# Second graph attention network: the order of scores, evictions and block turns on VectorE and TensorE

**Trace summary.** The page is one execution under the profiler, slowest core; times in us unless marked ns, Lnnn a source line. Parts: engine busy times, 40 slices in busy tenths (PEclk is TensorE's granted clock), DMA queues, the critical chain, the costliest instruction groups (busy, mean ns, idle before and its releaser), DMA issues.

```text
span 1409.3 us, 24136 instructions
## 1 busy us (share of the span) xinstructions
PE 1324.7 (94%) x10060; PEld 1141.2 (81%) x10060; DVE 970.9 (69%) x1712; ACT 775.6 (55%) x1261; POOL 200.3 (14%) x101
## 2 busy tenths in 40 slices
PE   9999999999999989978799999789999999999798
PEld 8999533699743579878788999769899999988796
DVE  8745777745677778776677677777677767767555
ACT  3445888545788646555545554544445554436354
POOL 0210676200387400001001000001000000000100
PEclk9999999999999999999899999899999999998999
DMA  9356364135354234055143453063455555223200
GB/s 362 103 192 183 117 202 124 61 126 184 124 168 129 56 119 157 1 206 192 52 183 132 169 172 121 23 247 135 140 197 169 171 195 179 96 115 144 79 1 23
DMA packets 31118, 195.59 MB, mean 139 GB/s; under 512 B 4241, under 2 KB 4369, under 8 KB 15010
## 3 DMA queue, kind: packets, MB, share of 16 engines
q1 hardware_dynamic: 31010, 194.05, 40.5%
HBM read 183.81 MB, written 3.93 MB: 133 GB/s over the span
## 4 chain that ended last, share of the span: by engine, by line
PE 73%; DVE 16%; ACT 6%; POOL 3%; issue 2%; DMA 0%; DVEq 0%; SPq 0%; ACTq 0%
PE PS L358 56%; PE PS L979 6%; PE PS L988 5%; DVE WL L301 3%; PE PS L363 3%; POOL WK L1174 2%; PE PS L619 2%; POOL WL L308 1%; ACT WH L294 1%; DVE SM L535 1%; DVE WK L1849 1%; ACT WK L1824 1%; DVE WK L1854 1%; DVE GS L485 1%; ACT GS L481 1%
## 5 line engine op out<-in xcount | busy, mean ns | idle before, releaser
L301 DVE TENSOR_TENSOR WL<-w,WH 128x768 fp32r<-128x768 f32 x373 | 354.8, 963 | 190.3 <-ACT WH L294 187.6
L294 ACT ACTIVATE WH<-w 128x768 fp32r<-128x768 f32 x381 | 315.4, 840 | 248.3 <-PE PS L358 234.6
L358 PE MATMUL PS<-XS,WH 128*128 128x256 f32 x2292 | 417.5, 285 | 14.2 <-DVE XS L485 7.1
L358 PEld LDWEIGHTS PS<-XS,WH 128*128 128x128 f32 x2292 | 355.8, 190 | 18.5 <-issue 11.1
L358 PE MATMUL PS<-XS,WL 128*128 128x256 f32 x1146 | 324.7, 283 | 0.0
L358 PEld LDWEIGHTS PS<-XS,WL 128*128 128x128 f32 x1146 | 217.8, 190 | 0.0
L1112 DVE TENSOR_TENSOR WK<-PS,WK 128x1024 f32<-128x1024 f32 x128 | 156.7, 1224 | 55.4 <-ACT PS L1056 54.4
L1174 POOL TENSOR_TENSOR WK<-WK 128x1024 f32<-128x1024 f32 x64 | 152.6, 2387 | 207.7 <-ACT WK L1053 207.7
L358 PE MATMUL PS<-WH,GS 128*128 128x256 f32 x864 | 160.4, 285 | 4.6 <-issue 1.4
L1056 ACT ACTIVATE PS<-PS 128x1024 f32<-128x1024 f32 x128 | 129.4, 1011 | 34.3 <-PE PS L979 34.3
L358 PEld LDWEIGHTS PS<-WH,GS 128*128 128x128 f32 x864 | 135.7, 190 | 7.1 <-issue 3.9
(11 more groups left out here) (268 smaller groups left out, 1980.8 us busy)
## 6 DMA issues: line engine op xcount, KB each, us to landing
w<-f2W_in SPq DMA_DIRECT2D x40, 1152.0 KB, 5.4
w<-Wrel_in SPq DMA_DIRECT2D x12, 1152.0 KB, 7.1
WK<-qrep_in SPq DMA_DIRECT2D x16, 768.0 KB, 5.3
w<-f1Wi_in SPq DMA_DIRECT2D x8, 1152.0 KB, 5.4
w<-f1Wo_in SPq DMA_DIRECT2D x8, 1152.0 KB, 5.1
w<-f3Wqkv_in SPq DMA_DIRECT2D x6, 1152.0 KB, 13.6
RT<-qg_rows SPq DMA_DIRECT2D x16, 384.0 KB, 6.3
RT<-AS SPq DMA_DIRECT2D x32, 192.0 KB, 6.7
```

Source lines behind the costliest of these rows:

```text
L294: A.e.activation(w_hi(i), w_raw(i), ACT.Copy).then_inc(*hi("w", i))
L301: V.e.tensor_tensor(w_lo(i), w_raw(i), w_hi(i), ALU.subtract).then_inc(*lo("w", i))
L358: ins = T.e.matmul(o, l, r, start=i == 0 and first, stop=i == n - 1 and last, skip_group_check=lint)
```

**Old kernel.**

| what | value |
|---|---|
| median of three runs | 1410.28 us (1408.41 to 1412.36) |
| profiled execution, its own time | 1411.12 us |
| its span in the profile | 1409.3 us |
| TensorE busy in the span | 1324.7 us, 94% |
| VectorE, ScalarE busy | 970.9 us (69%), 775.6 us (55%) |
| mean granted TensorE clock | 0.976 |
| 886 to 894 us: TensorE, VectorE, ScalarE busy; clock | 3.62, 5.73, 4.38 of 8 us; 0.77 |
| 894 to 902 us | 8.00, 7.27, 7.79 of 8 us; 0.80 |
| 902 to 910 us | 5.11, 3.75, 3.14 of 8 us; 0.84 |
| 910 to 915 us | 4.53, 3.04, 1.09 of 5 us; 0.92 |
| 915 to 920 us | 3.71, 3.76, 3.47 of 5 us; 1.00 |
| 920 to 934 us | 12.53, 12.10, 5.96 of 14 us; 1.00 |

**Task.**

```python
def gat_layer(x, W, att_src, att_dst, bias, src, dst, heads, out_ch, concat):
    n = x.shape[0]
    h = (x @ W.T).reshape(n, heads, out_ch)
    a_src = jnp.einsum('nhc,hc->nh', h, att_src)
    a_dst = jnp.einsum('nhc,hc->nh', h, att_dst)
    e = a_src[src] + a_dst[dst]
    e = jax.nn.leaky_relu(e, NEG_SLOPE)
    m = jax.ops.segment_max(e, dst, num_segments=n)
    ex = jnp.exp(e - m[dst])
    denom = jax.ops.segment_sum(ex, dst, num_segments=n)
    alpha = ex / (denom[dst] + EPS)
    msg = alpha[:, :, None] * h[src]
    out = jax.ops.segment_sum(msg, dst, num_segments=n)
    ...
    return out + bias
h = gat_layer(x, W1, att_src1, att_dst1, b1, src, dst, heads=8, out_ch=128, concat=True)
h = jax.nn.relu(h)
out = gat_layer(h, W2, att_src2, att_dst2, b2, src, dst, heads=1, out_ch=768, concat=True)
```

**Change tried.** On VectorE all eight heads are scored first; then come the sums and evictions of heads 0 to 3, the sums of heads 4 to 7, and the evictions of their two halves with the lower parts of blocks 0 to 3 between. On TensorE the turns of blocks 0 to 3 stand behind the last aggregate instead of ahead of it, and those of blocks 4 to 7 ahead of step 2 of the linear layer instead of step 4. ScalarE and VectorE prepare one more weight tile of the linear layer ahead of the heads.

```diff
-        def gat_vec(g, evac, at=nothing):
+        def gat_vec(g, evac, at=nothing, leaves=True):
...
-                if i >= 2:
+                if i >= 2 and leaves:
                     leave(i - 2)
...
-            def at(i):
-                if i == 9:
-                    h2_turn(0, 0)
-
-            gat_pe(gat2, lambda o, h: as_rows(gat2, o, h), lambda: T.wait_ge(act, "g2xl", 768, 1), at)
+            gat_pe(gat2, lambda o, h: as_rows(gat2, o, h), lambda: T.wait_ge(act, "g2xl", 768, 1))
+            h2_turn(0, 0)
 
             def between(u, k):
-                if (u, k) == (0, 4):
+                if (u, k) == (0, 2):
                     h2_turn(4, 2)
...
             fetch("g2exp", ACT.Exp)
+            feed_act(ahead(v2 - 1))
...
-            def at(i):
-                if i == 9:
-                    for k in (0, 2):
-                        h2_lower(k)
-
-            gat_vec(gat2, scale_add(g2o, lambda m, c: row("g2b1")[:, c], 128, lambda: V.wait_ge(*row_sem("g2b1"))), at)
+            feed_vec(ahead(v2 - 1))
+            gat_vec(gat2, None, nothing, False)
+            evac = scale_add(g2o, lambda m, c: row("g2b1")[:, c], 128, lambda: V.wait_ge(*row_sem("g2b1")))
+
+            def both_sums(h0):
+                dv = gat2.den[:, :, h0:h0 + 4]
+                V.wait_ge(act, "g2a_exp", h0 + 3)
+                V.e.tensor_scalar(dv, dv, 1e-16, None, ALU.add).then_inc(*vec())
+                V.wait_ge(vec)
+                V.e.reciprocal(dv, dv).then_inc(*vec())
+                V.wait_ge(vec)
+
+            def four_heads(m, h0):
+                V.wait_ge(pe, "g2a_o", m, h0)
+                evac(m, h0, h0 + 4, 0, 128, ps("g2a_o", m, h0)[:, 0:512], gat2.den[:, m, :])
+                vec.also("g2a_o", m, h0)
+
+            both_sums(0)
+            for m in range(2):
+                four_heads(m, 0)
+            both_sums(4)
+            for m in range(2):
+                four_heads(m, 4)
+                h2_lower(2 * m)
             for k in (4, 6):
                 h2_lower(k)
```

**Forecast.** Between 901 and 918 us no engine was full and TensorE waited on a chain through VectorE. A linear layer 4.0 us earlier plus 1.5 us from the hole gave 5.5 us, so 1405.0 us, range 1401.5 to 1408.5.

**Effect.** Change in run time: -0.35%.

The changed kernel took 1406.06 us (median of 8 runs, 1404.48 to 1407.35) against 1409.76 us for the kernel before on the same chips; the medians differ by 3.7 us. The ratio of the runs, which is not simply that of the two medians, is 0.9965, 95% interval 0.9948 to 0.9981, so 4.9 us less (2.7 to 7.3). Timed again in twelve runs it took 1407.71 us against 1411.15 us, ratio 0.9977 (0.9965 to 0.9990), so 3.2 us less (1.4 to 4.9).

A forecast was written before the change was run, and what follows sets the result against it.

The forecast's parts named there:

- Head 7's exponentials 3.0 us earlier, the lull gone: At 901 to 903 us, scoring head 7 earlier starts ScalarE's exponentials 3.0 us earlier; TensorE's lull shrinks to some 0.2 us.
- The half clock behind the lull, 1.3 us: Behind TensorE's lull, the slow clock on about 12 multiplications is given back, worth 1.3 us.
- The new gap of 1.2 us ahead of the linear layer: Between the turns' end at 907.3 us and the linear layer's start near 908.5, a new 1.2 us gap.
- the 4.0 us forecast: The linear layer starts near 908.5 instead of 912.50 us, 4.0 us gained.
- costs nothing: Turns of blocks 0 to 3 move behind the last aggregate at no cost, since TensorE does the same work.
- The hole at the fifth block, 1.5 us: Between 915.6 and 917.98 us, turns 4 to 7 two blocks earlier let blocks 2 and 3 cover the latency, worth 1.5 us.
- The early weight tile fits into idle time: Preparing the linear layer's third weight tile early fits into idle time near 888 us.
- The strongest way to the other side, half clock behind the 1.2 us gap: The gap halves the clock for the linear layer's first eight blocks, which cost 6 us more; time 1411 us.
- The sum of 5.5 us "kept to the end, as TensorE bounds what follows": The whole gain of 5.5 us lasts to the program's end, because TensorE bounds what follows.
- Faster by over 0.3%: Whole program's time falls by over 0.3%, given a chance of 0.66.

**Why the prediction was right in the stretch, and what fell short at the end.**

The forecast was 1405.0 us (1401.5 to 1408.5); 1406.06 us was measured. The main cause of the gain is one place in VectorE's instruction order. VectorE divided heads 0 to 3 by their sums (2.36 us, with 0.7 us of sums ahead) before it scored head 7; ScalarE waited 2.96 us for these scores, and TensorE about as long (2.89 us) for the exponentials. With this eviction alone moved behind head 7's scores, the stretch from head 0 to the second attention took 42.1 us instead of 46.5 (4.4 us less); with the whole change 40.8 us, in two profiles of two. The Trainium skill, "TensorE: Matmul & The Clock Gate", section "Architectural detail: the array is 16× 32×32, not 1× 128×128", has it that ScalarE and VectorE work their queues strictly first in, first out. By that rule an instruction that nobody waits for delays all behind it, and the trace of the kernel before agrees: head 7's scores start only at the eviction's end, though VectorE was done with head 6's scores at about 901.2 us and the last matrix that had to be turned first was turned by 900.6 us.

```profile
904.22 0.86 DVE L1849 SCALAR_TENSOR_TENSOR WK<-PS,SM,WK 128x256 f32<-128x256 f32 x2
```

- *Head 7's exponentials 3.0 us earlier, the lull gone.* Right: 3.0 us by matching the two traces.
- *The half clock behind the lull, 1.3 us.* Right in kind: 1.55 us. In the kernel before, with the lull filled by dummy multiplications, head 7's turn took 0.44 instead of 0.88 us, head 6's aggregate 0.89 instead of 1.71 and the turns of the first blocks 0.67 instead of 1.28, 1.9 us in all, while the time did not fall (ratio 1.0006), as the dummies ran 2.9 us past the lull: the clock follows the lull and is not the cause.
- *The new gap of 1.2 us ahead of the linear layer.* It came, 1.36 us, and the layer started 20.47 us into the stretch against 24.50, the 4.0 us forecast. Part of that agreement is luck: the gap was larger than forecast, and 0.4 us that nobody forecast was gained on heads 0 and 1. That the turns' new place "costs nothing" is the part of this step that fails. With the eviction later but the turns still ahead of the last aggregate, the wait there was only 0.5 us and the layer started at 20.06 us. The gap takes back 0.9 us, as long as the last aggregate takes: from the turns to the layer it is 1.56 us with either order (upper part on ScalarE, lower part on VectorE), and the aggregate no longer stands in that time. The forecast of the layer's start held this cost, though its sentence denied it. The order of the second evictions on VectorE is not what makes the gap, for VectorE stood idle for 0.61 us ahead of the first lower part, until ScalarE had the upper one.
- *The hole at the fifth block, 1.5 us.* Right: 1.66 us in the traces, and 1.57 us when these turns alone were put back.
- *The early weight tile fits into idle time.* Right, and it does nothing that two profiles could show: without it the stretch took 40.9 us.
- *The strongest way to the other side, half clock behind the 1.2 us gap.* It did not happen: the granted clock from 905 to 910 us was 1.00.
- *The sum of 5.5 us "kept to the end, as TensorE bounds what follows".* The sum was right in the stretch, 5.75 us; "kept to the end" is the step that the runs do not bear out. The measured times gave 4.9 us (2.7 to 7.3) and, timed again, 3.2 us (1.4 to 4.9), which leaves 5.5 outside. "Faster by over 0.3%" was met by the first set (0.35%) and not by the second (0.23%). In the first pair of profiles 4.1 us went again behind the stretch. Two places of half clock had a part in it, 0.83 between 997 and 1007 us, where the kernel before has 1.00 in the same work (the line by itself), and again behind 1307 us:

```profile
997.00:1007.00 10.00, 10.00 (x57) 8.63 (x58) 5.71 (x11) 2.54 (x3) 0.00 (x0) 0.83 0.34 120
...
1307.00:1317.00 10.00, 8.08 (x52) 7.71 (x50) 3.82 (x5) 4.29 (x6) 4.46 (x3) 0.66 0.07 31
```

```profile
1005.00:1015.00 10.00, 10.00 (x73) 8.84 (x72) 6.50 (x12) 3.05 (x4) 0.00 (x0) 1.00 0.43 131
```

The table shows what the code outside the stretch, which is the same, took in nine profiles:

| kernel | ahead of the stretch | stretch | behind it |
|---|---|---|---|
| before | 888.00 | 46.53 | 474.8 |
| before, again | 888.33 | 46.68 | 478.1 |
| lull filled with dummies | 886.00 | 47.54 | 477.4 |
| change, time filled up with dummies | 883.88 | 52.63 | 478.7 |
| eviction later, alone | 885.80 | 42.14 | 478.8 |
| change | 885.94 | 40.78 | 478.9 |
| change, again | 884.90 | 40.78 | 479.9 |
| change, turns of blocks 4 to 7 put back | 887.95 | 42.35 | 477.6 |
| change without the early tile | 888.52 | 40.88 | 479.8 |

The part ahead scatters by 4.6 us, that behind by 5.1 us, more than the effect looked for. So what a single pair of profiles shows of this give-back is no evidence: the kernel before alone differs by 3.3 us behind the stretch. What stays open is whether the change brings any of it. For it speak the times, 3.2 us where the stretch says 5.75 (interval to 4.9), and with the eviction later alone 1.3 us (at most 2.8) where the stretch says 4.4; against it, that the same kernel has the short and the long tail. One place sorts the profiles. In the ten microseconds of work that begin 53 us behind GpSimd's first piece after the stretch (at 1005 us in the kernel before), the granted clock was 1.00 in both profiles of the kernel before and with its lull filled. With head 7 scored first it was 0.83 in four profiles, 0.66 in the one filled up with dummies, and 1.00 with the turns of blocks 4 to 7 put back. An estimate from these clocks is 1.7 us lost there (0.17 of 10 us). This is a sign that the change brings part of the loss, and no proof: nine profiles are few, one goes the other way, and how the order of the heads would reach work that starts 70 us behind the stretch was not shown. Some 1 to 3 us may be lost on average.

**What to carry to other kernels.**

On an engine that works in order, ask of each long piece of work who waits for it next and who waits for what stands behind it; an eviction that is needed late goes behind the scores that the whole chain needs now. A producer and consumer chain across three engines (turn, upper part, lower part) wants its first piece started as many steps early as its latency is long; two steps of 0.75 us covered it here. And a gain of a few microseconds is read from a stretch of the trace with fixed marks at both ends, as 40.78 us in two profiles of two, while the time of the whole program blurs it: the code outside moved by up to 5.1 us from profile to profile.

**What the runs showed of the hardware.**

- In the kernel before, after 2.9 us without work, TensorE came back at 1.2 GHz: granted clock 0.57 from 907 to 911 us, eight multiplications in 1.71 us against 0.89, and in a second profile 1.86 us. In the changed kernel, after a gap of 1.36 us, it stayed at 2.4 GHz (1.00).
- The places of half clock differ between executions of one kernel: 0.80 and 1.00 over the same ten microseconds of work in two profiles of the kernel before. The Trainium skill, "TensorE: Matmul & The Clock Gate", section "What's actually happening", states that the window over which activity is watched runs free and is not reset when a kernel starts, so that the point of change varies from run to run. The profiles agree that the places vary; they do not show why.
- A multiplication of plain f32 with 256 columns is recorded twice and took 0.43 us for the pair (5.61 us for 13), while a multiplication of the rounded type took about 0.13 us for the same columns (24 in 3.09 us, with only the eviction later).
